# Token tower: the first pair's coefficients spread on chip, and the expert table built in smaller pieces

## What was changed

- The first pair of batches no longer waits for the way through DRAM: four VectorE operations spread its coefficients into `rows_x` with a selecting column, and 24 matmuls (`hidden_expanded`) take them with weight rows that a matmul with ones copies to all partitions. The other seven pairs still go through the scratch. ScalarE writes the weight rows out of PSUM ahead of its store to the scratch; the loads back go out on SyncE's and GpSimd's queues, no longer on ScalarE's.
- The tokens are loaded in four quads by ScalarE's and GpSimd's queues, ahead of other work there, and one ScalarE operation takes their absolute value. GpSimd makes the weight rows' parts while the root is taken.
- The table is built from chunks of 2 experts in place of 4: two chunks ahead of the steps, one in step 1, one in step 8, the shared entry in step 8, four in turn 0 (`turn(i, ...)` with i = 0). The route's five small operations and the parts of the inner weights move from ahead of the steps to the end of VectorE's turn 1. SyncE's wait for the route stays where it was, ahead of its turns.
- ScalarE's queue takes two of the last four stores. Of the `keep_awake` matmuls, 18 fewer run (28, 10 and 4 for 36, 14 and 10).

```diff
-CHUNK = 4
+CHUNK = 2
+EXPANDED = 1
...
+        rows_x = at("rows_x", [P, EXPANDED, PARTS * 2, NG, P], F16, 8 * T)
+        w_rows = at("w_rows", [P, PARTS, 2, H], F16, 16 * T)
...
-        def load_rows(eng, quads):
+        def load_rows(eng, quads, there):
 
 
             eng.wait_ge(s_scratch, 32)
             eng.wait_ge(s_zero, 1)
             for quad in quads:
-                tokens = scratch.rearrange("r (u k t) -> k r u t", k=QUADS, t=HALF)
-                eng.dma_start(mlp_x[quad * P // QUADS:(quad + 1) * P // QUADS:P // QUADS // ROWS, :, :], tokens[quad]).then_inc(s_rows, 16)
+                tokens = scratch.rearrange("r (k u t) -> k r u t", k=QUADS, t=HALF)
+                eng.dma_start(mlp_x[quad * P // QUADS:(quad + 1) * P // QUADS:P // QUADS // ROWS, EXPANDED:, :],
+                              tokens[quad][:, EXPANDED:, :]).then_inc(there, 16)
+
+        def load_tokens(eng, quads, there):
+
+            by_quad = x.rearrange("(u e) (h j f) -> e h u j f", e=2, h=2, f=P)
+            for quad in quads:
+                eng.dma_start(x_sb[rows(quad), :], by_quad[quad // 2, quad % 2]).then_inc(there, 16)
...
+        def store_side(eng, n, f):
+
+            eng.dma_start(out[B1, (4 * f + 2 * n) * P:(4 * f + 2 * n + 2) * P, :].rearrange("(k p) d -> p k d", p=P),
+                          by_half(y_out[:, Q1, :])[:, f, 2 * n:2 * n + 2, :]).then_inc(end["store"], 16)
...
+            sp.dma_start(wi_sb[0:D, :], wi_t).then_inc(s_load["ffn"], 16)
+            sp.dma_start(wi_sb[D:P, :], wi_t).then_inc(s_load["ffn"], 16)
 
             sp.wait_ge(s_prep, PREP_PARTS)
             store_rows(sp, 0)
-            load_rows(sp, (0, 1))
+            load_rows(sp, (0, 1), s_rows)
...
+                store_side(sp, n, 0)
...
+            load_tokens(pool, (2, 3), s_load["x_pool"])
...
-            pool.wait_ge(s_prep, PREP_PARTS)
+            pool.wait_ge(s_prep, PREP_VAR)
...
+            load_rows(pool, (2, 3), s_rows_pool)
...
-            keep_awake(36, ps_c[:, :])
+            keep_awake(28, ps_c[:, :])
             pe.wait_ge(s_gw, GW_STEPS)
+            pe.wait_ge(s_ones, 2)
+            pe.matmul(ps_o[:, :], ones16[:, :], gw_part[:, :, :, :].rearrange("o n v h -> o (n v h)"), start=True, stop=True)\
+              .then_inc(s_w_rows, 1)
...
-            keep_awake(14, ps_c[:, :])
-            pe.wait_ge(s_gw_rows, 2)
-            pe.wait_ge(s_rows, 16 * QUADS)
+            keep_awake(10, ps_c[:, :])
+            pe.wait_ge(s_w_rows, 2)
...
+            def project(u, e):
+                b = 2 * (u - 1) + e
+                wait(pe, s_gelu, b + 1)
+                wait(pe, s_ht[e], u - 1)
+                for f in range(2):
+                    m = pe.matmul(hid[e][f * D:(f + 1) * D, :], w2_sb[:, :],
+                                  probs[:, b % 4, f * HALF:(f + 1) * HALF], start=True, stop=True)
+                m.then_inc(s_w2, 1)
+
+            def hidden_expanded(u):
+
+
+                wait(pe, s_gelu, 2 * u)
+                pe.wait_ge(s_expand, NG * (u + 1))
+                terms = [(0, 0, v) for v in range(2)] + [(1, 0, v) for v in range(2)] + [(0, 1, v) for v in range(2)]
+                for t, (w_part, x_part, v) in enumerate(terms):
+                    for quad in range(QUADS):
+                        e, f = quad // 2, quad % 2
+                        m = pe.matmul(ps_s[:, e, f * HALF:(f + 1) * HALF], w_rows[rows(quad), w_part, v, :],
+                                      rows_x[rows(quad), u, 2 * x_part + v, :, :].rearrange("p j f -> p (j f)"),
+                                      start=(t == 0), stop=(t == len(terms) - 1))
+                        if t == len(terms) - 1 and f == 1:
+                            m.then_inc(s_hid, 1)
+
             def mlp_step(u):
 
 
-                if u < STEPS:
+                if u == 1:
+                    project(1, 0)
+                if u == EXPANDED:
+                    pe.wait_ge(s_gw_rows, 2)
+                    pe.wait_ge(s_rows, 32)
+                    pe.wait_ge(s_rows_pool, 32)
+                if u < EXPANDED:
+                    hidden_expanded(u)
...
-                    keep_awake(10, ps_c[:, :])
+                    keep_awake(4, ps_c[:, :])
...
-            act.dma_start(x_sb[:, :], x.rearrange("b (q f) -> (b q) f", f=P)).then_inc(s_load["x"], 16)
+            load_tokens(act, (0, 1), s_load["x"])
...
+            act.wait_ge(s_half, 2)
+            act.activation(warm[:, 2:3], eps_sb[:, 0:1], ACT.Sqrt).then_inc(s_warm, 1)
+            act.wait_ge(s_load["x"], 32)
+            act.wait_ge(s_load["x_pool"], 32)
+            act.activation(tok_a[:, :], x_sb[:, :], ACT.Abs, bias=1.0, scale=-1.0 / 127.5).then_inc(s_tokens, 1)
...
+            act.wait_ge(s_w_rows, 1)
+            act.activation(w_rows[:, :, :, :].rearrange("p n v h -> p (n v h)"), ps_o[:, :], ACT.Identity).then_inc(s_w_rows, 1)
             act.wait_ge(s_prep, PREP_PARTS)
             store_rows(act, 1)
-            load_rows(act, (2, 3))
...
+                store_side(act, n, 1)
...
-            dve.wait_ge(s_load["x"], 16)
-            step(dve.tensor_scalar(tok_a[:, 0, :], x_sb[:, :], 1.0 / 127.5, -1.0, ALU.mult, ALU.add))
-            step(dve.tensor_scalar(tok_a[:, 1, :], tok_a[:, 0, :], -1.0, None, ALU.mult))
-            step(dve.tensor_tensor(tok_a[:, 2, :], tok_a[:, 0, :], tok_a[:, 1, :], ALU.max))
...
+            dve.wait_ge(s_ident, 4)
+            step(dve.tensor_reduce(place_in_quad[:, :], ident[:, :].rearrange("p (k m) -> p m k", k=QUADS)[:, 0:EXPANDED * NG, :],
+                                   AX.X, ALU.add), chained=False)
...
+            for u in range(EXPANDED):
+                for j in range(NG):
+                    dve.tensor_scalar(rows_x[:, u, :, j, :], mr_part[:, :, :, :].rearrange("p n k f -> p (n k) f"),
+                                      place_in_quad[:, NG * u + j:NG * u + j + 1], None, ALU.mult).then_inc(s_expand, 1)
...
-            entry(dve.tensor_copy(staging[:, E:E + 1, :], shared_sb[:, :, :]))
...
-            to_entries(slice(E, E + 1))
...
-            dve.wait_ge(s_load["route"], 16)
-            dve.tensor_scalar(route_f[:, 0, :], route_i[:, :], -float(E), None, ALU.add).then_inc(s_route, 1)
...
+            def shared_to_table():
+                entry(dve.tensor_copy(staging[:, E:E + 1, :], shared_sb[:, :, :]))
+                to_entries(slice(E, E + 1))
...
+                if u == 8:
+                    experts_to_table(3 * CHUNK)
...
+                    experts_to_table(2 * CHUNK)
...
+                    shared_to_table()
+
+            def route_and_inner():
+
+                dve.wait_ge(s_load["route"], 16)
...
                 begun = isinstance(i, int) and i == 0
                 if begun:
-                    experts_to_table(2 * CHUNK)
-                    experts_to_table(3 * CHUNK)
+                    for n in range(4, E // CHUNK):
+                        experts_to_table(n * CHUNK)
...
+                if isinstance(i, int) and i == 1:
+                    route_and_inner()
...
```

More of the change, by code:

```diff
@@ L50 @@
 TINY = 1e-30
-PREP_FOLD = 5
+PREP_FOLD = 2
 GW_STEPS = 1 + 4 + 2 + 2
-PREP_VAR = 18
-PREP_PARTS = 25
+PREP_VAR = 15
+PREP_PARTS = 23
 TERMS = 3
@@ L107, in tower @@
         ones = sb("ones", [D, P])
+        ones16 = sb("ones16", [1, P], F16)
+        place_in_quad = sb("place_in_quad", [P, EXPANDED * NG])
         w1_sb = sb("w1_sb", [D, H])
@@ L142, in tower @@
         stat = sb("stat", [P, 12])
-        tok_a = early("tok_a", [P, 3, P])
+        tok_a = early("tok_a", [P, P])
         tok_v = early("tok_v", [P, P])
@@ L201, in tower @@
         scratch = nc.dram_tensor("mlp_rows", [ROWS, B * T], F16, kind="Internal").ap()
-        s_load = {k: sem(f"s_load_{k}") for k in ("w1", "rows", "x", "w2", "ln_b", "route", "ffn", "table")}
+        s_load = {k: sem(f"s_load_{k}") for k in ("w1", "rows", "x", "x_pool", "w2", "ln_b", "route", "ffn", "table")}
         s_ident = sem("s_ident")
@@ L207, in tower @@
         s_prep = sem("s_prep")
+        s_tokens = sem("s_tokens")
         s_usum = sem("s_usum")
@@ L214, in tower @@
         s_rows = sem("s_rows")
+        s_expand = sem("s_expand")
+        s_w_rows = sem("s_w_rows")
+        s_rows_pool = sem("s_rows_pool")
         s_route = sem("s_route")
@@ L453, in _ @@
                 sp.wait_ge(end["out"], n + 1)
-                for f in range(2):
-                    sp.dma_start(out[B1, (4 * f + 2 * n) * P:(4 * f + 2 * n + 2) * P, :].rearrange("(k p) d -> p k d", p=P),
-                                 by_half(y_out[:, Q1, :])[:, f, 2 * n:2 * n + 2, :]).then_inc(end["store"], 16)
+                store_side(sp, n, 0)
             sp.wait_ge(end["store"], 64)
@@ L601, in scores @@
                     m.then_inc(s_score, 1)
-            def mlp_step(u):
-                if u < STEPS:
+            def project(u, e):
[18 more added lines that the diff above has]
+                            m.then_inc(s_hid, 1)
+            def mlp_step(u):
```

(48 more changed lines are left out.)

## The computation

```python
def tower(x, W1, b1, ln_g, ln_b, W2, b2, route_id, Wi, bi, Wr, br, Ws, bs, Wo, bo):   # x: 16 x 1024 ids
    s = x / 127.5 - 1                                   # one number per token
    feats = sqrt((s * cos_p) ** 2 + (s * sin_p) ** 2)   # = |s| in all 64 features
    h = gelu(layernorm(feats @ W1 + b1) * ln_g + ln_b) @ W2 + b2          # 16 x 1024 x 64
    n = layernorm(h)
    h = h + softmax(n @ n.T / 8) @ n                    # attention inside each batch of 1024 tokens
    y = relu(layernorm(h) @ Wi.T + bi)                  # 64 -> 128
    for l in range(2):                                  # every 256 tokens have one of 16 experts
        y = relu(y @ Ws[l].T + bs[l] + y @ Wr[l, e].T + br[l, e] + y)
    return h + y @ Wo.T + bo
```

## Baseline

| quantity | value |
|---|---|
| median of 3 runs | 344.13 us (344.11 to 344.51) |
| the profiled execution | 344.23 us, span 342.1 us |
| busy PE (TensorE) | 332.7 us, 97% of the span |
| busy DVE (VectorE) | 264.3 us, 77% |
| busy ACT (ScalarE) | 254.2 us, 74% |
| busy POOL (GpSimd) | 153.7 us, 45% |
| PE busy from 0 to 12.6 us | 9.59 us |
| PE busy from 12.6 to 24.5 us | 10.41 us |
| PE busy from 24.5 to 45 us | 19.60 of 20.5 us |
| PE busy from 60 to 80 us | 20.00 of 20.0 us |
| PE busy from 80 to 320 us | 239.98 of 240 us |

### Its profile

How to read it: one execution, slowest core, us unless ns; L and a number is a source line. 1 busy time by engine, 2 the same in 40 slices (tenths; PEclk the granted TensorE clock), 3 DMA queues, 4 the chain that set the end, 5 groups by cost and what they waited for, 6 DMA issues and landing times.

```text
span 342.1 us, 7276 instructions
## 1 busy us (share of the span) xinstructions
PE 332.7 (97%) x2122; PEld 139.0 (41%) x2122; DVE 264.3 (77%) x454; ACT 254.2 (74%) x495; POOL 153.7 (45%) x159
## 2 busy tenths in 40 slices
PE   6989999999999999999999999999999999999995
PEld 2424333333443434443434444434443434343553
DVE  7899958647676888787988798878888896846563
ACT  1268796668787979788787878787878787777772
POOL 4201321173645465647373737383647465613210
PEclk9999999999999999999999999999999999999998
DMA  5400230044343535454545453544454545544303
GB/s 178 146 27 3 45 81 0 2 92 136 89 117 95 122 89 145 103 131 115 131 92 154 92 153 90 145 101 130 90 152 94 152 92 144 124 131 137 86 0 92
DMA packets 76682, 35.02 MB, mean 102 GB/s; under 512 B 65686, under 2 KB 74456, under 8 KB 76536
## 3 DMA queue, kind: packets, MB, share of 16 engines
q1 hardware_dynamic: 74916, 32.13, 37.9%
q0 software_dynamic: 192, 2.25, 1.8%
q10 hardware_dynamic: 1556, 0.43, 0.5%
HBM read 2.74 MB, written 4.46 MB: 21 GB/s over the span
## 4 chain that ended last, share of the span: by engine, by line
PE 88%; DVE 8%; ACT 1%; issue 1%; DMA 0%; SPq 0%; DVEq 0%; ACTq 0%
PE ps_o L649 34%; PE ps_s L599 26%; PE ps_a L677 3%; PE ps_c L712 3%; PE ps_c L657 3%; PE ps_a L695 2%; PE ps_b L698 2%; PE ps_a L698 2%; PE ps_b L695 2%; PE ps_a L696 2%; PE ps_b L696 2%; PE ps_o L634 1%; PE ps_a L634 1%; DVE table L1104 1%; PE ps_s L787 1%
## 5 line engine op out<-in xcount | busy, mean ns | idle before, releaser
L907 ACT ACTIVATE probs<-ps_s 128x1024 f32<-128x1024 f32 x128 | 130.6, 1036 | 10.7 <-PE ps_s L599 8.3
L649 PE MATMUL ps_o<-probs,xn 128*64 128x512 f32 x512 | 118.0, 599 | 0.0
L599 PE MATMUL ps_s<-lo_hi,hi_lo 64*128 64x512 f16 x256 | 76.7, 378 | 0.0
L599 PE MATMUL ps_s<-hi_lo,lo_hi 64*128 64x512 f16 x256 | 75.8, 378 | 0.0
L505 POOL TENSOR_TENSOR lnstat<-lnstat,minus_half 128x8 f32<-128x8 f32 x31 | 60.9, 1964 | 2.4
L649 PEld LDWEIGHTS ps_o<-probs,xn 128*64 128x64 f32 x512 | 33.5, 136 | 66.7 <-issue 60.7
L1214 DVE SCALAR_TENSOR_TENSOR h_lo<-h_hi,h 128x512 f16<-128x512 f16 x56 | 46.1, 822 | 5.8
L511 POOL TENSOR_TENSOR hl<-xn,hl 128x512 f16<-128x512 f32 x16 | 18.6, 1160 | 68.2 <-DVE hl L1190 68.2
L599 PE MATMUL ps_s<-hi_lo 64*128 64x512 f16 x128 | 48.1, 376 | 0.0
L599 PE MATMUL ps_s<-lo_hi 64*128 64x512 f16 x128 | 48.1, 376 | 0.0
L1209 DVE TENSOR_SCALAR h_hi<-h 128x512 f16<-128x512 f32 x56 | 31.1, 555 | 16.4 <-ACT h L930 16.4
(11 more groups left out here) (207 smaller groups left out, 592.9 us busy)
## 6 DMA issues: line engine op xcount, KB each, us to landing
wsel<-table SPq DMA_DIRECT2D x56, 193.0 KB, 2.2
lo_hi<-hi_lo SPq DMA_DIRECT2D x32, 128.0 KB, 2.3
out_h<-y_out SPq DMA_DIRECT2D x15, 256.0 KB, 2.6
stage<-in_experts POOLq DMA_DIRECT2D x1, 2064.0 KB, 8.0
wide<-stage SPq DMA_DIRECT2D x8, 129.0 KB, 2.1
hi_lo<-hl SPq DMA_TRANSPOSE x16, 3.1
out_h<-y_out SPq DMA_DIRECT2D x4, 64.0 KB, 1.9
yn_t<-hl SPq DMA_TRANSPOSE x15, 3.1
```

The source lines that it names most:

```text
L599: m = pe.matmul(ps_s[:, c % 2, f * HALF:(f + 1) * HALF], keys[f][:, c * P:(c + 1) * P], queries[f][:, f * HALF:(f + 1) * HALF], start=(n = ...
L649: m = pe.matmul(ps_o[f * D:(f + 1) * D, :], xn[:, q, c * D:(c + 1) * D], probs[:, c, f * HALF:(f + 1) * HALF], start=(c == 0), stop=(c == ...
L907: act.activation(probs[:, c, :], ps_s[:, c % 2, :], ACT.Exp, scale=float(D) ** -0.5, accum_out=denom[:, q, c:c + 1]).then_inc(s_exp, 1)
```

## Timing with the edit

New time over old: 1.0197, so slower.

| quantity | before | after |
|---|---|---|
| median | 344.12 us (4 runs, 343.94 to 344.51) | 350.89 us (4 runs, 350.00 to 352.08) |
| ratio, 95% interval | | 1.0197 [1.0166, 1.0229] |
| the profiled execution | 344.23 us, span 342.1 us | 352.08 us, span 350.1 us |

The change makes the kernel 6.8 us slower. The profiled execution after is the longest of its four, so stretches of it are compared with other runs where that matters.

The account below looks back on a forecast made before the run. The prediction took TensorE as the bound from about 57 us on. It summed 344.13 - 2.2 (head) - 0.9 (tail) + 4.7 (stop) = 345.7 us, with a range of 343.0 to 348.3.

Parts of the forecast that it names:

- Where the time is set: From about 57 us TensorE hardly stops; what counts is when it gets there, any new stop, and the tail.
- The head: Before the steady turns: step 2's transposes come about 2.6 us earlier, step 8's table pieces take back 0.4; gain 2.2 us.
- A way to a faster kernel: Head: first bias add 5.4 us earlier, all kept, same stop: 342.5 us; chance of faster by over 0.2%: 0.22.
- The stop: Before batch 2's scores: SyncE's wait for the route delays transpose and swaps by 6.0 us; TensorE stands 4.7 us.
- The stretch behind the stop: TensorE's work after the stop: full, so it does not win the stop back; no further loss in the sum.
- The tail: Last four stores, issued one after the other in 1.98 us: two queues save about 0.9 us.

## Afterwards

### Why the prediction had the direction and the cause, but not the size

The main cause of the loss is one wait in SyncE's queue. That queue waits for the route ahead of all its turns, and the change computes the route only at the end of VectorE's turn 1. The transposing DMA of batch 2, which does not use the route, is held behind that wait, and TensorE stands 5.85 us with nothing to do. With the wait moved to turn 2, ahead of the first DMA that uses the route, the changed kernel took 342.11 us in place of 350.89; with the late route alone, the kernel before took 351.78 us in place of 344.17.

The prediction was 345.7 us, between 343.0 and 348.3. It forecast a slower kernel by this very wait, and that came. Its size failed in three steps: a stretch at half clock that it left out, a stop that it made too short, and a saving at the end that did not come. Step by step:

- **Where the time is set.** It said that TensorE hardly stops from about 57 us on, so that a stop is paid in full and a lead is kept. That held within 0.2 us with the wait moved: the lead was 2.40 us at step 2 and still 2.40 us at the context transposes of turn 1 (63.02 against 65.42 us); it was 2.24 us in the last turn (320.18 against 322.42).
- **The head, forecast at 2.2 us: 2.40 us.** The first pair's coefficients, spread on chip, were to bring the transposes of step 2 forward by 2.6 us, and table pieces in step 8 to take back 0.4. They came 2.40 us earlier, and the table pieces cost nothing on the path, so that two small misses nearly cancelled, which is luck. A way to a faster kernel had been named too, in which VectorE's first bias addition comes 5.4 us earlier and all of it is kept: that addition came 4.85 us earlier (19.67 against 24.52 us), but the transposes of step 2 only 2.40. In the changed kernel's profiled execution only 0.84 us of the lead was left at turn 1, because the granted clock was 0.50 from 23 to 26 us; the kernel with the wait moved kept 1.00 there with the same work, and six filler matmuls in step 1 then brought nothing (342.39 us). The mean granted clock was 0.985 in that execution and 0.989 to 0.990 in the changed kernel's other three; with the late route alone, where the traced head kept 1.00, it was 0.988 to 0.990. This points to a fall in the head in the profiled execution alone, but the other heads were not traced.
- **The stop, forecast at 4.7 us: 5.85 us.** SyncE was to be let go 1.0 us behind VectorE's last cast of turn 1, and TensorE to wait for the swaps behind it. The mechanism was as foretold, but this term was too small: SyncE was let go 1.84 us behind the cast (73.24 against 71.40 us), and from the last swap's issue to TensorE's start it was 2.5 us in place of 2.3. The route's operations took about 1 us in the head before, and 1.9 us here: the third of them, on 64 numbers, took 1.08 us in place of 0.21. It started at 71.63 us, inside a GpSimd operation that ran from 71.48 to 72.64, and ended at 72.71. The Trainium skill, page "SBUF — State Buffer", section "SBUF: two separate sides", says that a VectorE operation with two SBUF inputs and a GpSimd operation that reads SBUF take a shared port pair as a lock, and that the later one waits out the other. The trace agrees for this pair: the VectorE operation ended 0.07 us behind GpSimd's. It does not for every pair: a VectorE operation with two inputs on `wi_part` took 0.29 us from 73.49 us, as in the head before, inside a GpSimd operation listed from 72.88 to 74.52 us.
- **The stretch behind the stop, forecast at nothing: 2.3 us.** This step failed by omission: the forecast let TensorE go on at its former speed behind the stop. The granted clock, 1.00 when TensorE went idle, was 0.50 (the level of 1.2 GHz) when it began again, and twelve score and eight context matmuls took 5.57 us in place of 3.27. With 26 filler matmuls in the stop, the stop stayed at 5.9 us, the clock at 1.00, and the same stretch took 3.27 us. The Trainium skill, page "TensorE: Matmul & The Clock Gate", section "What's actually happening", says that the throttled state is the default and that activity releases it; the two runs agree. The size varies: with the late route alone the stretch took 4.77 us in the profiled execution, 1.5 us more than 3.27.
- **The tail, forecast at 0.9 us saved: nothing saved.** This step failed too. Two queues for the last four stores were to save the time of issuing them one after the other, and they did cut the issue from 1.98 to 1.0 us. But the stores took 2.3 and 2.8 us (medians) from issue to landing in place of 1.9, the longest 3.0 in place of 2.2, and from the last addition to the end it was 3.43 us with the wait moved (336.67 to 340.1), against 3.18 before. What counts at the end is when the last store lands, and the forecast took the time to landing as fixed. No run put the stores alone back on one queue; that the two queues made the landings longer is argued from the traces and not shown.

The sum with measured terms is 344.1 - 2.4 + 5.9 + 2.3 + 0.3 = 350.2 us, against 350.89; the remaining 0.7 us is open. In the profiled execution (352.08 us) another 0.3 us came in later turns (the shift against the kernel before grew from 7.40 to 7.72 us), and the clock's fall in the head cost it 1.6 us; what the other executions lost in these two places was not traced.

### What to carry to other kernels

When a computation is moved later, look up every wait on it, and what stands behind each wait in its queue. SyncE issued its DMAs in order here, so that a wait placed ahead of its loop held everything in the loop, also what does not need the value. The route came about 7 us later than this queue wanted to go on, and that turned a gain of 2.1 us into a loss of 6.8; moving that wait to just ahead of the first DMA that needs the route gave the gain back. And when a stop like this one of 5.85 us is forecast for TensorE, look at the granted clock behind such stops in the traces at hand, and price the stretch behind it at that clock.

### What the runs showed of the hardware

- A VectorE operation on one partition and 64 numbers took 1.08 us beside a running GpSimd operation, and 0.21 us alone. In the kernel before with the late route alone it took 1.09. The head shows it a second time: where the change moves GpSimd's work on the weight rows forward, the multiplication of `tok_y` and `tok_v` took 0.70 us in place of 0.29 (from 10.76 us, GpSimd's operation from 10.65 to 11.31).
- After 5.85 us without a matmul the granted clock was 0.50 until about 84 us, 4.5 us into the work behind the stop. With the late route alone, after 5.82 us, it was 0.50 until past 82 us, and 1.00 from 83 us on. In the head a stretch with TensorE busy 1.4 of 2 us was followed by 0.50 in one profiled execution and by 1.00 in another.
- Split between two queues, four 64 KB stores were issued in 1.0 us in place of 1.98, and their median time from issue to landing was 2.3 and 2.8 us in place of 1.9.
